# Causal mask: from an accumulated matmul on TensorE to an addition on VectorE, and the clearing of a buffer from GpSimd to VectorE

## The diff under test

Three things are different. The four mask matmuls of each item are gone: a mask of 128 by 16 in fp32 is built once at the opening (two index tables by GpSimd, four small operations by VectorE), and `centre` begins with an addition of scores and mask from PSUM into `sm`; the maximum and the subtraction then read `sm` in SBUF instead of PSUM. TensorE may write a score bank again once the addition has read it, where before it waited for the subtraction. And `kx` is cleared by VectorE as its first instruction, while GpSimd clears `vbd`; GpSimd no longer builds `rows_of` and `causal`.

```diff
-        rows_of = sb("rows_of", [S, PAIR, S], BF16)
-        causal = sb("causal", [S, SEGS, S], BF16)
+        row_i = sb("row_i", [P, 1], I32)
+        row_f = sb("row_f", [P, 1])
+        place_i = sb("place_i", [P, S], I32)
+        place_f = sb("place_f", [P, S])
+        mask = sb("mask", [P, S])
...
@@ GpSimd, opening @@
-            nc.gpsimd.memset(rows_of[:], 0.0).then_inc(s_const, 1)
-            nc.gpsimd.memset(causal[:], 0.0).then_inc(s_const, 1)
+            nc.gpsimd.iota(row_i[:], pattern=[[0, 1]], base=0, channel_multiplier=1).then_inc(s_const, 1)
+            nc.gpsimd.iota(place_i[:], pattern=[[1, S]], base=0, channel_multiplier=0).then_inc(s_const, 1)
...
-            nc.gpsimd.affine_select(out=rows_of[:], in_=rows_of[:], compare_op=ALU.not_equal, fill=1.0,
-                                    base=0, pattern=[[0, PAIR], [-1, S]], channel_multiplier=1)
-            nc.gpsimd.affine_select(out=causal[:], in_=causal[:], compare_op=ALU.is_ge, fill=-1.0e9,
-                                    base=0, pattern=[[0, SEGS], [-1, S]], channel_multiplier=1).then_inc(s_const, 1)
...
-            nc.gpsimd.memset(kx[:], 0.0).then_inc(s_const, 1)
             nc.gpsimd.memset(vbd[:], 0.0).then_inc(s_const, 1)
...
@@ VectorE, opening (SP, GpSimd, ScalarE and TensorE: s_const 9 becomes 7; SP and TensorE also wait for cleared) @@
-            dve.wait_ge(s_const, 9)
+            nc.vector.memset(kx[:], 0.0).then_inc(cleared, 1)
+            dve.wait_ge(s_const, 6)
+            nc.vector.tensor_scalar(row_i[:], row_i[:], S - 1, None, ALU.bitwise_and).then_inc(mask_done, 1)
+            dve.wait_ge(mask_done, 1)
+            nc.vector.tensor_copy(row_f[:], row_i[:]).then_inc(mask_done, 1)
+            nc.vector.tensor_copy(place_f[:], place_i[:]).then_inc(mask_done, 1)
+            dve.wait_ge(mask_done, 3)
+            nc.vector.tensor_scalar(mask[:], place_f[:], row_f[:], -1.0e9, ALU.is_gt, ALU.mult).then_inc(mask_done, 1)
+            dve.wait_ge(mask_done, 4)
...
@@ VectorE, centre @@
-                nc.vector.reduce_max(mx[:, k % 2], scores, axis=AXX).then_inc(centred, 1)
-                dve.wait_ge(centred, 2 * k + 1)
-                nc.vector.tensor_tensor(sm[:, k % 2], scores, mx[:, k % 2].unsqueeze(2).to_broadcast([P, SEGS, S]),
+                nc.vector.tensor_tensor(sm[:, k % 2], scores, mask[:].unsqueeze(1).to_broadcast([P, SEGS, S]),
+                                        ALU.add).then_inc(centred, 1)
+                dve.wait_ge(centred, 3 * k + 1)
+                nc.vector.reduce_max(mx[:, k % 2], sm[:, k % 2], axis=AXX).then_inc(centred, 1)
+                dve.wait_ge(centred, 3 * k + 2)
+                nc.vector.tensor_tensor(sm[:, k % 2], sm[:, k % 2], mx[:, k % 2].unsqueeze(2).to_broadcast([P, SEGS, S]),
                                         ALU.subtract).then_inc(centred, 1)
...
@@ TensorE, scores @@
-                wait(pe, centred, 2 * (k - 1))
-                for r in range(4):
-                    nc.tensor.matmul(score[32 * r:32 * r + 32, k % 2], rows_of[:].rearrange("p a s -> p (a s)"),
-                                     causal[:].rearrange("p g t -> p (g t)"), start=True, stop=False)
+                if k >= 2:
+                    pe.wait_ge(centred, 3 * (k - 2) + 1)
...
-                                           kx[:, k % 2, :, l], start=False, stop=(l >= GL - 4))
+                                           kx[:, k % 2, :, l], start=True, stop=True)
```

More of the change, by code:

```diff
@@ L880, in attention_stage @@
         centred = sem("centred")
+        mask_done = sem("mask_done")
         exp_done = sem("exp_done")
@@ L957, in _ @@
                 sp.dma_start(dst, src).then_inc(s_w, 16)
-            sp.wait_ge(s_const, 9)
+            sp.wait_ge(s_const, 7)
+            sp.wait_ge(cleared, 1)
             for step in range(STEPS):
@@ L1033, in place_values @@
                     nc.gpsimd.dma_start(vbd[rows, k % 2, g], vtr[rows, k % TURN_RING, g % 2]).then_inc(v_placed[k % 2], 16)
-            pool.wait_ge(s_const, 9)
+            pool.wait_ge(s_const, 7)
             for step in range(STEPS):
@@ L1047, in _ @@
             act.wait_ge(s_w, 16 * 4)
-            act.wait_ge(s_const, 9)
+            act.wait_ge(s_const, 7)
             def normalise(k):
@@ L1083, in exponent @@
             def exponent(k):
-                wait(act, centred, 2 * k + 2)
+                wait(act, centred, 3 * k + 3)
                 nc.scalar.activation(sm[:, k % 2], sm[:, k % 2], ACT.Exp).then_inc(exp_done, 1)
@@ L1307, in _ @@
             pe.wait_ge(s_w, 16 * 4)
-            pe.wait_ge(s_const, 9)
+            pe.wait_ge(s_const, 7)
+            pe.wait_ge(cleared, 1)
             TAKEN_BY = {"router": (router_taken, 1), "norm": (norm_taken, 1), "proj": (proj_taken, 2),
```

## The program it belongs to

```python
def _forward(hidden_states, ...):            # S = 16, B = 1024, H = 256
    S, B, H = hidden_states.shape
    ln1 = _ln(hidden_states, ln1_weight, ln1_bias)
    qkv = (ln1 @ qkv_weight.T).reshape(S, B, N_KV, (Q_PER_KV + 2) * HEAD_DIM)   # 8 kv heads, 16 heads of 16
    ...
    scores = jnp.einsum('sbhd,tbhd->bhst', q, k) / jnp.sqrt(jnp.float32(HEAD_DIM))
    causal = jnp.tril(jnp.ones((S, S), bool))
    attn = jax.nn.softmax(jnp.where(causal[None, None], scores, NEG), axis=-1)   # NEG = -1e9
    attn_out = jnp.einsum('bhst,tbhd->sbhd', attn, v).reshape(S, B, H)
    hidden_after_attn = hidden_states + attn_out @ proj_weight.T
    x = _ln(hidden_after_attn, ln2_weight, ln2_bias).reshape(-1, H)
    ...  # router, top 2 of 8 experts, their two matmuls, sum
```

## Where the time went without the edit

| | |
|---|---|
| time, median of three | 6447.79 us |
| profiled execution, its own time | 6448.49 us |
| its span | 6446.7 us |
| busy: TensorE, VectorE, ScalarE, GpSimd | 94%, 66%, 55%, 78% of the span |
| the attention stage's steady part looked at | 3900 to 4200 us |

### Its profile

How to read it: one execution, slowest core, us unless ns; L and a number is a source line. 1 busy time by engine, 2 the same in 40 slices (tenths; PEclk the granted TensorE clock), 3 DMA queues, 4 the chain that set the end, 5 groups by cost and what they waited for, 6 DMA issues and landing times. The chain is left out here.

```text
span 6446.7 us, 78759 instructions
## 1 busy us (share of the span) xinstructions
PE 6085.9 (94%) x25311; PEld 3902.1 (61%) x25312; DVE 4238.7 (66%) x5700; ACT 3553.7 (55%) x6456; POOL 5053.7 (78%) x3844
## 2 busy tenths in 40 slices
PE   7999999999999999999998699996999999999999
PEld 3444444444444444444443488885888888888887
DVE  6999999999999999999999567787000000000000
ACT  5677676767676776777676478873222222222221
POOL 6999999999999999999999687762445555554554
PEclk9999999999999999999999999998999999999999
DMA  3545554555555555555544334443666666666554
GB/s 122 165 164 170 165 171 162 164 168 168 165 164 172 165 166 166 170 162 165 170 166 161 99 100 124 124 128 72 180 183 181 189 185 180 189 186 179 178 169 123
DMA packets 562603, 1028.78 MB, mean 160 GB/s; under 512 B 90578, under 2 KB 256980, under 8 KB 527632
## 3 DMA queue, kind: packets, MB, share of 16 engines
q1 hardware_dynamic: 455088, 668.00, 32.6%
q0 software_dynamic: 107104, 355.74, 18.7%
HBM read 925.79 MB, written 88.08 MB: 157 GB/s over the span
## 5 line engine op out<-in xcount | busy, mean ns | idle before, releaser
L365 POOL TENSOR_TENSOR m_dbu<-m_du,m_bb 128x1024 f32<-128x1024 f32 x1024 | 2398.7, 2381 | 0.0
L743 PE MATMUL m_y_bank<-m_prod,m_ident 128*128 128x512 f32 x4096 | 1976.8, 612 | 147.3 <-POOL m_prod L374 147.3
L516 ACT ACTIVATE m_decay<-m_delta,m_a_neg 128x512 f32<-128x512 f32 x2048 | 1419.4, 695 | 725.7 <-DVE m_h L626 723.8
L743 PEld LDWEIGHTS m_y_bank<-m_prod,m_ident 128*128 128x128 f32 x4096 | 788.8, 196 | 1126.7 <-issue 907.5
L1795 DVE TENSOR_SCALAR e_ye<-e_ybank,e_share 128x256 f32<-128x256 f32 x270 | 118.2, 479 | 1768.3 <-PE e_ybank L1828 1768.3
L626 DVE TENSOR_TENSOR_SCAN m_h<-m_decay,m_h_end,m_dbu 128x512 f32<-128x512 f32 x1024 | 1258.5, 1265 | 3.6 <-ACT m_decay L516 2.5
L626 DVE TENSOR_TENSOR_SCAN m_h<-m_decay,m_dbu 128x512 f32<-128x512 f32 x1024 | 1196.2, 1204 | 12.6 <-ACT m_decay L516 12.0
L1776 ACT ACTIVATE e_a<-e_ubank 128x512 f32<-128x512 f32 x540 | 322.5, 597 | 1473.4 <-PE e_ubank L1819 1472.2
L374 POOL TENSOR_TENSOR m_prod<-m_h,m_cb 128x1024 f32<-128x1024 f32 x416 | 989.6, 2379 | 18.1 <-issue 13.7
L1819 PE MATMUL e_ubank<-e_xT,s_w 128*128 128x256 f32 x4320 | 978.4, 380 | 1.3 <-ACT e_xT L1767 1.3
L1828 PE MATMUL e_ybank<-s_w,e_a 128*128 128x256 f32 x4320 | 954.5, 379 | 0.7 <-ACT e_a L1776 0.7
(11 more groups left out here) (213 smaller groups left out, 6506.5 us busy)
## 6 DMA issues: line engine op xcount, KB each, us to landing
m_bb<-rows_bc SPq DMA_DIRECT2D x1024, 256.0 KB, 3.6
m_cv<-rows_bc SPq DMA_DIRECT2D x608, 256.0 KB, 3.8
m_cb<-rows_bc SPq DMA_DIRECT2D x416, 256.0 KB, 3.3
m_xin<-in_x SPq DMA_DIRECT2D x32, 512.0 KB, 5.6
m_xres<-in_x SPq DMA_DIRECT2D x32, 512.0 KB, 5.4
x<-m_xres SPq DMA_DIRECT2D x32, 512.0 KB, 6.0
a_xa<-x SPq DMA_DIRECT2D x64, 256.0 KB, 2.8
a_xr<-x SPq DMA_DIRECT2D x64, 256.0 KB, 3.2
```

The lines of the kernel that those rows point to most:

```text
L365: nc.gpsimd.tensor_tensor(dbu[:, slot], du[:, q[1], p * PC:(p + 1) * PC], bb[:, slot].unsqueeze(1).to_broadcast([P, PC, T]), ALU.mult).the ...
L516: nc.scalar.activation(decay[:, cc], delta[:, r, c], ACT.Exp, scale=a_neg[:, c, n:n + 1]).then_inc(decay_done, 1)
L743: ins = nc.tensor.matmul(y_bank[:, cc], ident[:], prod[:, slot, cc], start=False, stop=(n == NS - 1))
```

## A guess before measuring

TensorE, busy in 150.00 of 150.00 us, was taken as the bound of attention's steady part; 23 us from the mask matmuls plus 6 us from the opening, with the addition hidden, gave 29 us: 6418 us, between 6407 and 6432.

## Timing with the edit

New time over old: 0.998, so close to no change.

| | before | after |
|---|---|---|
| time, median of 18 runs each | 6450.32 us (6445.64 to 6453.02) | 6437.09 us (6435.26 to 6440.02) |
| ratio | | 0.998, 95% interval 0.9973 to 0.9987 |
| profiled execution, its span | 6446.7 us | 6435.9 us |

The kernel is 13.2 us faster by the medians and 10.8 us by the two profiled spans: faster, but less than half of the 29 us that were forecast, and the time lies above the range.

A forecast was written before the change was run, and what follows sets the result against it.

The forecast's parts named there:

- Taken from the bounding engine, 64 items give 64 x 0.39 = 25 us: Attention, TensorE: dropping the four mask matmuls saves 0.39 us an item over 64 items, 25 us, counted as 23.
- So the addition should be hidden: VectorE ahead of the projection's take: the added pass, about 0.7 us, fits in 2.3 us of idling an item.
- forecast slack of 1.2 us a step: VectorE's wait for the projection: 2.3 us an item, less 0.7 for the addition and 0.4 for the shorter step.
- [T]he maximum and the subtraction read SBUF instead of PSUM, at about the same price: VectorE's maximum and subtraction: reading SBUF in place of PSUM was claimed to cost about the same.
- The size of the matmuls' share: TensorE: an item's four mask matmuls run at the same time, 10.6 us for 27 items, 0.39 us an item.
- The opening: Set-up: GpSimd loses one clearing (priced 4.8 to 9.5 us) and two mask tables; 6 us faster.
- The way to the other side: Expert-choosing steps: VectorE's longer step delays TensorE 0.3 us x 64 = 20 us, about 6462 us; chance of slower 0.03.

## Looking back

### Why the prediction was wrong

The prediction was 29 us faster, 6418 us; the measured gain was 13.2 us by the medians (6450.32 to 6437.09 us) and 10.8 us by the profiled spans.

**The main cause.** The gain exists only where TensorE is full, in 44 steps of 0.33 us, 14.5 us in sum; in the fill and the drain of the pipeline other engines set the step, the change made these engines slower there, and 9.2 us were given back (2.7 in the fill, 6.4 in the drain, of which 2.3 in one step at a lower TensorE clock). With the mask returned to TensorE for the first 11 and last 9 items alone, the stage was 9.8 us shorter than in the changed kernel, 735.4 to 725.6 us, and the full steps did not move. The kernel's median fell by 5.9 us with that, to 6431.22 us; the trace is of its fastest run.

**The step that failed** was "Taken from the bounding engine, 64 items give 64 x 0.39 = 25 us", with only a discount of 2 us for the fill and none for the drain. It carried the bound of the steady stretch over to all 64 items. The steps at the ends are shorter, mostly 7.6 to 8.3 us instead of 10.86, because parts of TensorE's work are missing there, and so other engines come up:

- In the fill, GpSimd's own round of 7.83 to 7.98 us (issues of the value transfers and small statistics) was already no shorter than the steps, 7.7 us on the average. Taking work off TensorE could not shorten it. Instead it grew to 8.20 to 8.37 us.
- In the drain, VectorE is busy in 97% of the time, before as after. Six of its steps took 50.96 instead of 47.42 us, 0.59 us more each, with an addition of 0.68 us in each of them.
- A further 2.3 us of the drain's 6.4 us lie in one step behind the last addition. After 2.63 us of idling TensorE's granted clock was 0.50 there, and a group of matmuls took 1.94 instead of 1.08 us. The prediction had no such term. Whether other executions of this kernel have it, one trace does not show; the same step was 5.3 to 6.0 us long in the kernel before and in the four other kernels measured.

**"So the addition should be hidden"** was right for the full steps and wrong for the ends. The forecast slack of 1.2 us a step was measured as 1.0 us, and a kernel without any mask has full steps of the same length. In the drain that kernel is 8.2 us faster, 1.8 us of it in the step with the lower clock.

**"[T]he maximum and the subtraction read SBUF instead of PSUM, at about the same price"** was right for the operation by itself (686 and 692 ns in the full steps) and missed what it does to others. The subtraction now has two inputs in SBUF; a small GpSimd operation that starts inside it takes 0.72 instead of 0.20 us. With the sum kept in PSUM, and the same three operations on VectorE, that went back to 0.20 us, GpSimd's round to 7.88 us, and the fill lost 3.5 us. Without a mask, where the subtraction reads PSUM, the same operation took 0.20 us in five rounds in which it started inside the subtraction. The Trainium skill states this rule in "SBUF — State Buffer", section "Who interferes with whom": a VectorE instruction with two SBUF inputs contends with a GpSimd instruction that reads SBUF. The trace agrees, with these 0.72 against 0.20 us.

In the drain, the six steps that VectorE sets took 49.25 us with the sum in PSUM, 50.96 us with it in SBUF and 47.42 us in the kernel before: about half of what they lost belongs to the place of the sum and half to the addition. By the medians, keeping the sum in PSUM (6431.26 us) gave back as much as returning the mask to TensorE at both ends (6431.22 us). So where the sum was put cost at least as much as the added operation.

**The size of the matmuls' share.** The four mask matmuls were put at 0.39 us by their busy time. The matmuls behind them start 0.32 us after the first of them, and the step became 0.33 us shorter on the average of 44 (10.86 to 10.50 us in the two steps looked at): the tail of the group overlaps with its successor. Over 44 steps that is about 2.6 us.

**The opening** was put at 6 us and gave 4.15 us. The direction was right; a clearing takes 3.50 us on GpSimd and 3.47 us on VectorE, not the 4.8 to 9.5 us that the prediction took from operations of other kinds, and the new mask's set-up took 0.4 us of it back: with the clearing moved alone the opening was 4.6 us shorter.

**The way to the other side** that the prediction named, VectorE's longer step in the steps that choose experts, did not come about in the full steps. In the drain VectorE's longer step did set the pace, without making the kernel slower.

The sum in the two traces: -4.15 (opening) + 2.72 (fill) - 14.47 (full steps) + 6.44 (drain) = -9.46 us in the stage; 0.7 us lie ahead of it and 0.6 us behind it. The drain can't be read finer than about 2 us: it differed by 1.9 us between two kernels with the same operations there.

### What to carry to other kernels

A software pipeline has three stages with bounds of their own: price a change for the fill, the full steps and the drain, each from its own rows, and count only those items that pass while the relieved engine is full. Before moving an intermediate from PSUM to SBUF, look at what runs beside its readers: here a VectorE operation with two SBUF inputs held up a small operation of GpSimd (0.72 instead of 0.20 us), and that matters where GpSimd is the next bound. For a group of short matmuls take the distance from its start to the start of the next group, not its busy time.

### What was not expected of the hardware

While the score matmuls run (1.25 us an item: 32 columns wide, weights read from `qT` with a step of 128 elements), operations of VectorE and ScalarE that read or write SBUF can take about twice as long. For this, the 64 instructions of a line were split by whether they overlap with that group by more than 0.3 us. In the changed kernel the median of ScalarE's copy to `oT` is 0.57 us free (11 of them) and 1.17 us overlapped (53), that of the sum of exponentials on VectorE 0.69 (35) and 1.40 us (29), that of the maximum from SBUF 0.69 (58) and 1.34 us (6, all in the drain). With the sum kept in PSUM the maximum takes 0.69 us either way. So it is the access to SBUF that slows down, not VectorE; which part of the matmuls causes it was not tried. The same section of the Trainium skill, "Who interferes with whom" in "SBUF — State Buffer", states that TensorE and ScalarE never wait on anyone; here the measurement differs for ScalarE, and it decides. In the full steps this costs nothing, since VectorE and ScalarE have slack there. In the drain it lies on the path, but it was there before the change too: it fell on the subtraction then (1085 ns) and falls on the maximum now (1221 ns).
